# Gated-norm root chain ahead of the second tile's mask, and sums of updated rows one scan group later

### What does this kernel compute?

```python
x = x + 0.5 * ffn(layernorm(x), ...)
x = x + attn(layernorm(x), ...)
x = x + 0.5 * ffn(layernorm(x), ...)

# attn, for 2048 rows, 8 heads of 64, state 64, chunked:
zxbcdt = u @ W_in.T                     # z | xBC | dt
xBC = silu(conv_b + sum_k conv_w[:, k] * xpad[:, k:k+L, :])   # 4 taps
dt = softplus(dt + dt_bias); A = -exp(A_log)
y = ssd_scan(x * dt, A * dt, B, C) + D_param * x
g = y * silu(z)
y = g * rsqrt(mean(g * g) + eps) * norm_w
out = y @ W_out.T
```

### Which lines change?

In every scan group from the second on, the steps of the root chain that are left are all made before the mask of the second tile (`scan_in(k + 1)`); before, they stood between the taps of the first convolution block and behind it. The sums of the updated rows are taken out of `residual`. From the third group on, those of two groups before are made between that mask and the first taps; the last group makes those of the group before it behind its residual as well, and those of the last group are made at the end, where they were.

```diff
@@ def residual(b, between=None)
                     if between:
                         between()
-                sums_of(b * AG, AG, S["x1"])
@@ def group(b, q, front, prev)
                 norm()
+                while prev and norm.n < norm.count:
+                    norm()
                 scan_in(k + 1)
+                if b >= 2:
+                    sums_of((b - 2) * AG, AG, S["x1"])
                 if front:
                     conv(f, r, 0, chains)
                 weights_of(k + 1, 1)
@@
                 if prev:
                     ch.wait(norm.last)
                     residual(b - 1, sizes)
+                if not front:
+                    sums_of((b - 1) * AG, AG, S["x1"])
                 sizes()
                 from_before(k + 1, b, q, 1)
@@ behind the scan groups
             ch.wait()
             residual(GROUPS - 1)
+            sums_of((GROUPS - 1) * AG, AG, S["x1"])
             dve.wait_ge(S["x1"], nth(TILES))
             ffn(1)
```

### What did one profiled run look like?

One profiled execution on the slowest core, in us unless ns is written; L12 is line 12 of the kernel. 1 busy time (PEld: TensorE's weight loads), 2 busy tenths in 40 slices (PEclk: granted clock), 3 DMA queues, 4 the chain that ended last, 5 costly groups with the idle time before them and its releaser, 6 DMA issues.

```text
span 688.5 us, 11429 instructions
## 1 busy us (share of the span) xinstructions
PE 632.9 (92%) x3756; PEld 530.4 (77%) x3756; DVE 511.7 (74%) x1430; ACT 319.6 (46%) x577; POOL 306.8 (45%) x240
## 2 busy tenths in 40 slices
PE   0998899999997998999999999986988999999997
PEld 0777788988986976677686776845877889889887
DVE  3999877779896439687786877869799586586652
ACT  3653523524534436665466655653554435335322
POOL 1488674556624444333433344340153643644542
PEclk9999999999998999999999999999999999999999
DMA  9200200000000000000000000000000000000000
GB/s 337 90 2 1 69 2 1 1 1 1 1 0 1 1 1 0 1 1 2 0 0 0 0 0 0 0 1 0 1 1 1 0 31 0 30 0 0 30 1 31
DMA packets 6968, 11.12 MB, mean 16 GB/s; under 512 B 1040, under 2 KB 5904, under 8 KB 6544
## 3 DMA queue, kind: packets, MB, share of 16 engines
q1 hardware_dynamic: 6928, 10.63, 4.4%
HBM read 8.53 MB, written 2.10 MB: 15 GB/s over the span
## 4 chain that ended last, share of the span: by engine, by line
PE 59%; DVE 27%; issue 8%; ACT 2%; POOL 1%; SPq 1%; DVEq 0%; POOLq 0%; ACTq 0%
PE bank L1440 38%; PE bank L1585 16%; DVE work L813 5%; PE bank L1446 4%; DVE x L885 2%; DVE work L492 1%; DVE equal L586 1%; DVE work L610 1%; DVE work L855 1%; DVE equal L594 1%; DVE workr L720 1%; DVE work L598 1%; DVE work L588 1%; DVE equal L583 1%; DVE stats L503 1%
## 5 line engine op out<-in xcount | busy, mean ns | idle before, releaser
L1300 POOL TENSOR_TENSOR workr<-work,workr 128x512 fp32r<-128x512 f32 x64 | 102.3, 1599 | 163.4 <-ACT workr L995 163.3
L1585 PEld LDWEIGHTS bank<-wd,workr 128*128 128x128 f32 x768 | 102.6, 195 | 5.0
L1585 PE MATMUL bank<-wd,workr 128*128 128x256 f32 x768 | 104.6, 287 | 0.0
L1440 PE MATMUL bank<-workr,wg 128*128 128x512 f32 (+1 forms) x384 | 101.0, 398 | 1.1 <-DVE work L610 0.8
L1440 PE MATMUL bank<-workr,wu 128*128 128x512 f32 (+1 forms) x384 | 98.3, 391 | 0.0
L995 ACT ACTIVATE workr<-work 128x512 fp32r<-128x512 f32 x64 | 40.4, 630 | 105.1 <-PE bank L1585 61.5
L1446 PE MATMUL bank<-cst,work 128*128 128x128 f32 (+1 forms) x368 | 57.6, 281 | 32.2 <-DVE work L492 18.4
L1440 PEld LDWEIGHTS bank<-workr,wu 128*128 128x128 f32 x384 | 72.8, 190 | 15.6
L610 DVE SCALAR_TENSOR_TENSOR work<-work,bank 128x512 f32<-128x512 f32 x64 | 43.7, 683 | 52.0 <-PE bank L1440 23.1
L1446 PEld LDWEIGHTS bank<-cst,work 128*128 128x128 f32 (+1 forms) x368 | 43.2, 146 | 47.9 <-issue 30.6
L1440 PEld LDWEIGHTS bank<-workr,wg 128*128 128x128 f32 x384 | 69.1, 191 | 13.3 <-DVE work L610 1.2
(11 more groups left out here) (151 smaller groups left out, 1145.8 us busy)
## 6 DMA issues: line engine op xcount, KB each, us to landing
x<-in_u SPq DMA_DIRECT2D x4, 512.0 KB, 6.6
out<-x SPq DMA_DIRECT2D x3, 512.0 KB, 3.0
work<-in_wg SPq DMA_DIRECT2D x1, 1024.0 KB, 5.6
staged<-in_wu SPq DMA_DIRECT2D x1, 1024.0 KB, 7.7
staged<-in_wd SPq DMA_DIRECT2D x1, 1024.0 KB, 12.5
work<-in_win SPq DMA_DIRECT2D x1, 640.0 KB, 3.6
work<-in_de SPq DMA_DIRECT2D x1, 512.0 KB, 11.0
work<-in_ue SPq DMA_DIRECT2D x1, 512.0 KB, 11.7
```

The costliest lines, as they stand in the source:

```text
L1300: gp.tensor_tensor(gus[:, LO, n % 2, :], gu[:, n % 2, :], gus[:, HI, n % 2, :].bitcast(fp32), ALU.subtract)\
L1440: last = nc.tensor.matmul(out, lhsT, rhs, start=n == 0, stop=n == len(pairs) - 1)
L1585: last = nc.tensor.matmul(o, lhsT, rhs, start=u % NU == 0 and m == 0 and g % 2 == 0, stop=u == NU - 1 and m == 2, skip_group_check=True)
```

### How long did it take before?

| what | value |
|---|---|
| median of 3 runs | 689.25 us (688.71 to 692.11) |
| the profiled execution's own time | 690.26 us |
| its span | 688.5 us |
| TensorE (PE) busy | 632.9 us, 92% |
| VectorE (DVE) busy | 511.7 us, 74% |
| ScalarE (ACT) busy | 319.6 us, 46% |
| GpSimd (POOL) busy | 306.8 us, 45% |
| chain that ended last | PE 59%, DVE 27%, issue 8% |

### What happened to the run time?

Run time stayed within half a per cent, down by 0.41%.

The changed kernel took 688.72 us (median of 20 runs, 685.73 to 694.25) beside 692.06 us of the kernel before in the same runs: a ratio of 0.9959, 95% interval 0.9941 to 0.9977. That is 0.4% faster, 2.8 us of 692. The prediction was 684.2 us, 5 us less than 689.25, or 0.7% faster. Those 689.25 us were the median of three executions of the kernel before; over 20 executions it is 692.06. The profiled execution has a span of 686.8 us, where it was 688.5.

The account below looks back on a forecast made before the run. VectorE was taken to bound each scan group from first to last taps, then TensorE. Six groups at 0.9 us give 5.4, less a little, last group 0 to 0.5: 689.25 - 5 = 684.2 us, range 682.2 to 687.8.

Parts of the forecast that it names:

- The places: VectorE's idle times around the second tile's mask: seven root steps (about 1.45 us) fit in 1.71, sums (0.75 us) in 1.22.
- The first step that failed: Scan stage: sums and root chain moved together gain 0.9 us in each of six groups, 5.4 us.
- a little: Unsized amount taken off the 5.4 us, for taps that then meet their ScalarE copies.
- The sums were put at 0.7 us: Behind the residual: 0.75 us and their wait, less 0.1 us the step-size chain must wait, about 0.7 us a group.
- The chain's move was put at 0.2 us: First taps and behind the mask: root steps stretched these by about 0.3 us, of which only 0.2 us a group counts.
- The second step that failed: Last scan group, without taps: its chain for the next layer's factors only changes place, 0 to 0.5 us.
- The starting term: Whole kernel: the time before the change, 689.25 us, from which 5 us was subtracted.
- The rival named in the prediction: Each group: slowed sums and overlong root chain delay mask and first taps over 1 us; 691.5 us, no separate chance.

### Why was the prediction wrong?

**What the change did.** The kernel is 0.4% faster, and the sums of the updated rows are the main cause. Out of VectorE's path behind the residual, they alone shorten the scan stage by 3.10 of the 3.33 us that the whole change takes off it. The root chain of the gated norm, moved ahead of the mask, adds 0.23 us there and costs 2.67 us in the last group, 2.42 of them by a fall of TensorE's clock, of which 1.3 us come back later. The forecast was 5 us.

**What held.** The forecast was faster, and it is. The places were read rightly: seven root steps took 1.34 us in an idle time of 1.71 us, the sums 0.74 us in one of 1.22 us, and in the groups with a front (all but the last) neither the mask nor the first taps came later behind TensorE's operands.

**The first step that failed: that each of six groups gains 0.9 us, less "a little" for taps that wait for ScalarE.** The sum had 5.4 us and took 0.4 off; the scan won 3.33. Three things are in the difference.

- VectorE saved less. The sums were put at 0.7 us and saved 0.61. The chain's move was put at 0.2 us and saved 0.21 up to the first gating (VectorE's product with silu(z)) in one group and 0.07 in the next. The groups alternate: before the change, the gating started 5.47 and 5.33 us behind the mask, and the forecast had read one of the first kind. Over six groups that is 4.5 us (three of 0.82 and three of 0.67), not 5.4.
- TensorE and ScalarE set a limit that takes 0.14 us a group. Behind the mask TensorE runs without a break for 14.5 us and then hands ScalarE the operand of the fourth block of convolution taps. The copy ends 15.04 us behind the mask, before the change and after it. The fourth taps now start at 15.07, where they had started at 15.75 and 15.60; VectorE alone would have been ready at 14.93 (an estimate: its gating starts at 14.32, and before the change the taps followed 0.61 us behind it). So only 0.68 and 0.53 us could be won. In every kernel here the next group's mask comes 13.25 to 13.28 us behind the start of the fourth taps, one group aside, so what they gain is what the group gains.
- One group of the six is 0.28 us longer than the others, and why is open.

Together, 4.5 less 0.8 less 0.3 is 3.4 us, against 3.33 measured. With 1.3 us of TensorE's work a group left out, the copy ends at 14.48 us and the fourth taps of the changed kernel start at 14.75 without waiting for it. Against the kernel before with the same cut, the change is then worth 0.60 us a group: the sums save in full, but the gating now runs beside a GpSimd product (1.39 us, not 0.69), which takes what the chain's move saves.

**The second step that failed: that the last group's chain "only changes place", for 0 to 0.5 us.** The last group has no idle time ahead of its second mask (0.24 us, not 1.71), so the steps delay the mask, and VectorE's own path to the query products of the next layer grows by 0.2 us. That much was within the forecast. What it left out is TensorE's clock. TensorE's last sixteen transposes now run in two halves with 0.57 us between them, then comes the usual idle time of 2.9 us, and the clock falls from 2.4 to 1.2 GHz. The query products behind it take 5.44 us in place of 3.02. From the last group's first mask to the next layer's first gate product it is 36.99 us, before it was 34.32. With the chain put back in this group alone, it is 34.36 us and the clock stays up; with the change as it is and 2.9 us of useless products in TensorE's idle time, 34.54 us. A second profile of the change shows the same fall, and a second one with the chain put back shows none. That the clock is the cause is shown by these runs; which part of the thinner schedule lets it fall is not.

The Trainium skill, page "TensorE: Matmul & The Clock Gate", section "Part 1: The HAM clock gate (the "warmup" mystery)", says that TensorE's default state is the throttled one and that activity releases it. The traces agree: after the change the granted clock is 0.50 from 476 to 482 us, behind the idle time, and 1.00 again from 483 us with the query products running; with products added in the idle time it stays at 1.00.

**The starting term.** The sum started from 689.25 us, the median of three executions, and over 20 executions the kernel before takes 692.06. That is 2.8 of the 4.5 us between the forecast of 684.2 and the measured 688.72, and it has nothing to do with the change. From 692.06 us, a gain of 5 us would have given 687.1.

**The net.** The traces give 3.33 us won in the scan, 2.67 lost behind it, and 1.3 won back in the next layer. There, a fall of the clock that cost 1.3 us at 527 to 530 us is gone, and one at 510 to 513 that costs nothing has come in its place. That leaves 2.0 us, 0.3%, and the two timings of the change are 0.4% (0.9959, 0.9941 to 0.9977) and 0.3% (0.9972, 0.9956 to 0.9989). The 1.3 us were in no forecast, so that they offset half of the second failure is luck. The kernel with the last group's chain put back, 3.3 us or 0.48% by its trace, was timed at 0.9970 (0.9952 to 0.9988) and 0.9946 (0.9925 to 0.9967). The times are too coarse to tell a microsecond: one and the same kernel, the one with the chain put back, reached the second group's second mask at 287.0 us in one profile and at 285.6 in another, and the first of the two has one more fall of the clock, at 72 to 78 us.

**The rival named in the prediction** was that the sums are slowed and the chain outlasts its idle time, so that the mask comes late in each group. The sums were not slowed. The chain did outlast its idle time, but in the one group that the sum had set aside.

### What carries over to other kernels?

Work taken off the engine that ends the chain is worth at most the slack of the next engine at every meeting point of the loop; look for all of them, and take the smallest. Read two neighbouring passes of a loop: these alternated, and a saving of 0.21 us in one was 0.07 in the next. A loop's last pass, and the stage behind it, need their own reading: the idle time that the other passes offer may not be there. And when TensorE's work is moved apart near an idle stretch, look at the granted clock of what comes next. The short filler here took idle time alone and held it up. And a forecast of under 1% needs a starting time from more than three executions.

### What did the runs show of the hardware?

An idle time of 2.9 us ahead of the query products left the clock at 2.4 GHz in three kernels (before, the sums alone, the last group's chain put back) and let it fall in three others (the whole change, the chain alone, the change with less TensorE work). What differed was how TensorE's work lay before it: 2.11 us of transposes unbroken behind the last output product, or two halves with 0.57 us between them. Which trait of it decides isn't shown. In the kernel before with less TensorE work the clock fell earlier, to 0.50 from 467 to 473 us: the last output product took 3.78 us and not 1.99, the idle time ahead of the query products was 1.19 us, and they took 3.06.

A fall of the clock at the query products moved a later one: behind it the rest of the kernel took 201.0 to 201.1 us in four profiles of four, and 202.3 to 202.4 in the seven others. Such falls reach the same level and cost very different amounts: 2.4 us at the query products, where the clock was down for 6 us, 1.3 us for the one from 527 to 530 us, and nothing for the one from 510 to 513.

Some of VectorE's instructions are held up beside a GpSimd product: 0.16 us became 0.89 for a root step and 0.69 became 1.39 for a gating, both with two inputs in SBUF. A root step with one input (L440) was held up too: in the changed kernel it took 0.54 us beside a product at 452.34 us and 0.16 at 471.23, where GpSimd was idle. The sums (L503) were not: 0.74 us beside a GpSimd product, 0.75 alone. The Trainium skill, page "SBUF — State Buffer", section "Terms", says that VectorE and GpSimd share one pair of ports and that "the loser **fully blocks**"; the gating and the residual agree with it (the residual's 1.27 us became 0.47 once the product had moved away).

In every kernel with the sums moved, one group was 0.28 us longer than its neighbours (8.84 us from the first mask to the second in the changed kernel, elsewhere 8.57), and in the three without it none was. The delay is there at the first VectorE product behind the first mask (L835), which starts 1.66 us behind it and not 1.30. Why is open.
